# The first mixture's first layer with tokens stationary and 512 columns moving

## The edit

The stage for the first mixture becomes a function of its own, `stage_gated_experts`; the last mixture keeps `stage_experts`. In the first layer the tokens are stationary and a row of 512 weights of the expert moves; the hidden values come out with tokens on partitions, 512 features wide. The bias is one more product: a matrix that picks row e and row 32+e (made once by GpSimd in the token stage) by a table with the biases' high and low parts. The gate and the product are one instruction each over 256 columns, and TensorE then turns the fp32 activations, two transposes a block, before they are split. GpSimd copies no bias any more. The loops over the blocks of GpSimd and SyncE are unrolled. The table of biases is scaled and split by VectorE in the token stage, over 64 x 512. In the preparation for later stages, one 1 MB weight load shares the buffers of another and is issued later, by ScalarE.

```diff
+    def row_of(self, e, k):
+        at, n = 2 * k * self.NF * 128, KC * self.NF * 256
+        return [w[:].rearrange("p e k n -> p (e k n)").bitcast(mybir.dt.uint8)[:, bass.ds(e * n + at, 256 * self.NF)].bitcast(F16)
+                for w in (self.w1_hi, self.w1_lo)]
+    def pick(self, e):
+        return self.sel[:].rearrange("p e n -> p (e n)").bitcast(mybir.dt.uint8)[:, bass.ds(e * 256, 256)].bitcast(F16)
...
-            dve.tensor_scalar(m.b1[:, :, 0:m.NF // 2], m.b1[:, :, 0:m.NF // 2], WS, None,
-                              ALU.mult).then_inc(self.ready, 1)
+            dve.tensor_scalar(m.b1[:], self.b1[:], WS, None, ALU.mult).then_inc(self.ready, 1)
...
+        if m.gelu:
+            dve.scalar_tensor_tensor(m.b1[32:64], self.b1[32:64], WS, m.b1[32:64], ALU.mult,
+                                     ALU.subtract).then_inc(self.ready, 1)
...
+def stage_gated_experts(nc, core, m, d, prepare):
...
+                def first(n, e):
+                    p = n % 2
+                    pe.wait_ge(xb_ready, n + 1)
+
+                    need(pe, a_ready, n - 1)
+                    for k in range(KC):
+                        w_hi, w_lo = m.row_of(e, k)
+                        pe.matmul(ph[p][:], xb[p][:, k, :], w_hi, start=k == 0, stop=False)
+                        pe.matmul(ph[p][:], xb[p][:, KC + k, :], w_hi, start=False, stop=False)
+                        pe.matmul(ph[p][:], xb[p][:, k, :], w_lo, start=False, stop=False)
+                    pe.matmul(ph[p][:], m.pick(e), m.b1[:], start=False, stop=True).then_inc(h_ready, 1)
+
+                def flip(n):
+                    pe.wait_ge(a_ready, n + 1)
+
+                    need(pe, lo_ready, n)
+                    for f in range(FH):
+                        last = pe.transpose(pf[:, f, :], a[n % 2][:, f * 128:(f + 1) * 128], core.ident[:])
+                    last.then_inc(flipped, 1)
...
+                for n in range(N):
+                    if n + 3 < N:
+                        turn(n + 3)
+                    if n + 2 < N:
+                        e[n + 2] = expert(n + 2)
+                        first(n + 2, e[n + 2])
+                    if n + 1 < N:
+                        flip(n + 1)
+                    second(n, e[n])
+                    prepare.on_tensor(pe, n)
...
+                def open_gate(n):
+                    act.wait_ge(h_ready, n + 1)
+
+                    need(act, a_ready, n - 1)
+                    act.activation(gate[n % 2][:], ph[n % 2][:, H:2 * H], ACT.Gelu, scale=1.0 / WS).then_inc(gate_ready, 1)
+
+                def high(n):
+                    act.wait_ge(flipped, n + 1)
+
+                    need(act, y_ready, n - 1)
+                    act.activation(a_hi[n % 2][:], pf[:], ACT.Copy).then_inc(hi_ready, 1)
...
+                    dve.tensor_tensor(a[p][:], ph[p][:, 0:H], gate[p][:], ALU.mult).then_inc(a_ready, 1)
...
+                    dve.tensor_tensor(a_lo[n % 2][:], pf[:], a_hi[n % 2][:], ALU.subtract).then_inc(lo_ready, 1)
```

More of the change, by code:

```diff
@@ L134, with __init__ @@
 class Split:
-    def __init__(self, st, tag, loads):
+    def __init__(self, st, tag, loads, buf=None):
         self.loads = loads
-        self.buf = [st.sb(f"{tag}_{load[0]}_f32", list(load[1].shape)) for load in loads]
+        self.buf = buf or [st.sb(f"{tag}_{load[0]}_f32", list(load[1].shape)) for load in loads]
         self.landed = [st.sem(f"{tag}_{load[0]}_landed") for load in loads]
-        self.hi_done = st.sem(f"{tag}_hi")
+        self.hi_done, self.lo_done = st.sem(f"{tag}_hi"), st.sem(f"{tag}_lo")
     def load(self, sp):
@@ L153, in low @@
         dve.wait_ge(self.hi_done, n + 1)
-        dve.scalar_tensor_tensor(self.loads[n][3], self.buf[n][:], WS, self.loads[n][2], ALU.mult, ALU.subtract)
+        dve.scalar_tensor_tensor(self.loads[n][3], self.buf[n][:], WS, self.loads[n][2], ALU.mult, ALU.subtract).then_inc(self.lo_done, 1)
 class Ternary:
@@ L295, in __init__ @@
         self.d, self.w, self.g, FC = d, w, g, w.FC
-        self.s1 = Split(st, "s1", [(f"h{h}", d["s1"][:, h * 1024:(h + 1) * 1024], flat(w.s1_hi)[:, h * 1024:(h + 1) * 1024],
-                                    flat(w.s1_lo)[:, h * 1024:(h + 1) * 1024]) for h in range(2)])
         self.s2_f, self.gain = st.sb("s2_f", [128, FC, D]), st.sb("gain", [128, FC])
@@ L301, in __init__ @@
                           lambda dve, out, tot, inv: dve.tensor_scalar(out, tot, inv, 1e-6, ALU.mult, ALU.add), 1)
+        self.s1 = Split(st, "s1", [(f"h{h}", d["s1"][:, h * 1024:(h + 1) * 1024], flat(w.s1_hi)[:, h * 1024:(h + 1) * 1024],
+                                    flat(w.s1_lo)[:, h * 1024:(h + 1) * 1024]) for h in range(2)],
+                        [self.bg.buf[0][:, h * 1024:(h + 1) * 1024] for h in range(2)])
         self.b2_scaled = self.bg.neg[0:1, 0:2 * D].bitcast(F32)
@@ L310, in on_sync @@
             sp.dma_start(dst, src).then_inc(self.small, 16)
-        self.bg.load(sp, 0)
         sp.dma_start(self.g.lnw[:], d["ln_w"]).then_inc(self.ln, 16)
@@ L332, in on_scalar @@
                            ).then_inc(self.gained, 1)
+        if n == 12:
+            act.wait_ge(self.s1.lo_done, 2)
+            self.bg.load(act, 0)
         if n == 32:
@@ L513, in stage_tokens, with _ @@
         with nc.Block() as block:
+            @block.gpsimd
+            def _(pool):
+                mw.make_sel(pool)
             @block.sync
@@ L1203, in sb @@
             return ctx.enter_context(nc.sbuf_tensor(f"{self.name}_{name}", shape, dt))
-        self.b1 = sb("b1", [128, self.E, self.NF], F32)
+        if self.gelu:
+            self.b1, self.sel = sb("b1", [64, self.NF * 128], F16), sb("sel", [64, self.E, 128], F16)
+        else:
+            self.b1 = sb("b1", [128, self.E, self.NF], F32)
         self.router_hi, self.router_lo = (sb(n, [128, KC * self.E], F16) for n in ("router_hi", "router_lo"))
@@ L1246, in small_tiles @@
             self.gain = st.sb("gain", [128, m.E, m.FH])
+        if m.gelu:
+            self.b1, self.sel_made = st.sb("b1_f32", [64, m.NF * 128]), st.sem("sel_made")
         self.router = st.sb("router", [128, KC * m.E])
@@ L1263, in load_small @@
             sp.dma_start(self.gain[:].rearrange("p e f -> p (e f)"), d[m.name + "mult"]).then_inc(self.small, 16)
-        sp.dma_start(m.b1[:], d[m.name + "b1"]).then_inc(self.small, 16)
+        sp.dma_start(self.b1[:] if m.gelu else m.b1[:], d[m.name + "b1"]).then_inc(self.small, 16)
         sp.dma_start(self.router[:], d[m.name + "router"]).then_inc(self.small, 16)
@@ L1280, in high, with make_sel @@
         ins.then_inc(self.hi_done[b], 1)
+    def make_sel(self, pool):
+        m, made = self.m, Chain(pool, self.sel_made)
+        made.step(pool.memset(m.sel[:], 0.0))
+        for base in (0, -32):
+            made.step(pool.affine_select(out=m.sel[:], in_=m.sel[:], compare_op=ALU.not_equal, fill=1.0, base=base,
+                                         pattern=[[-1, m.E], [0, 128]], channel_multiplier=1))
     def scale_small(self, dve):
@@ L1296, in scale_small @@
                                  ALU.subtract).then_inc(self.ready, 1)
-        dve.wait_ge(self.ready, 4)
+        if m.gelu:
+            dve.scalar_tensor_tensor(m.b1[32:64], self.b1[32:64], WS, m.b1[32:64], ALU.mult,
+                                     ALU.subtract).then_inc(self.ready, 1)
+        dve.wait_ge(self.ready, 5 if m.gelu else 4)
     def low(self, dve, at):
@@ L1677, in _, with expert, turn, second @@
                 ch.step(dve.tensor_copy(m.ids[:], pids[:]))
-def stage_experts(nc, core, m, d, prepare=None):
+def stage_gated_experts(nc, core, m, d, prepare):
+    N, FH, H = m.blocks, m.FH, m.FH * 128
+    with Stage(nc, m.name + "x") as st:
+        two, three, four = range(2), range(3), range(4)
+        idx = [st.sb(f"idx{p}", [128, 1], U32) for p in four]
+        xg = [st.sb(f"xg{p}", [128, D]) for p in four]
+        xb = [st.sb(f"xb{p}", [128, 2 * KC, 128], F16) for p in two]
+        gate, a = ([st.sb(f"{n}{p}", [128, H]) for p in two] for n in ("gate", "a"))
+        a_hi, a_lo = ([st.sb(f"{n}{p}", [128, FH, 128], F16) for p in two] for n in ("ah", "al"))
+        yo, b2 = ([st.sb(f"{n}{p}", [128, D]) for p in two] for n in ("yo", "b2"))
+        pt = [st.ps(f"pt{p}", [128, 1024], F16) for p in two]
+        ph, py = ([st.ps(f"{n}{p}", [128, 512]) for p in two] for n in ("ph", "py"))
+        pf = st.ps("pf", [128, FH, 128])
+        idx_ready, gathered, turned = ([st.sem(f"{n}{p}") for p in four] for n in ("idx_ready", "gathered", "turned"))
+        b2_landed, stored = ([st.sem(f"{n}{p}") for p in two] for n in ("b2_landed", "stored"))
+        xb_ready, h_ready, gate_ready, a_ready, flipped, hi_ready, lo_ready, y_ready, y_out = (
+            st.sem(n) for n in ("xb_ready", "h_ready", "gate_ready", "a_ready", "flipped", "hi_ready", "lo_ready",
+                                "y_ready", "y_out"))
+        prepare = prepare(st)
+        with nc.Block() as block:
+            @block.gpsimd
```

(164 more changed lines are left out.)

## What the kernel has to compute

```python
def _L0_ffn_ref(x, gate_w, fc1_w, fc1_b, geglu_mult, fc2_w, fc2_b, ...):
    xt = x.reshape(-1, d)
    scores = softmax(xt @ gate_w.T)
    topk_w, topk_idx = top_k(scores, 3)
    topk_w = topk_w / (sum(topk_w) + 1e-20)
    h = einsum('td,efd->etf', xt, fc1_w) + fc1_b[:, None, :]
    xh, g = (h[..., :256], h[..., 256:])
    a = gelu(g, approximate=False) * xh * geglu_mult[:, None, :]
    yexp = einsum('etf,edf->etd', a, fc2_w) + fc2_b[:, None, :]
    y = einsum('etd,te->td', yexp, comb)
    ...
```

## Where the time went without the edit

| what | value |
|---|---|
| time, median of 3 runs | 1528.45 us (1528.3 to 1531.62) |
| the profiled execution | 1516.85 us, its span 1515.1 us |
| TensorE busy in the span | 1078.5 us (71%) |
| VectorE, ScalarE, GpSimd busy | 1060.7, 708.5, 502.0 us |
| mean granted TensorE clock | 0.832 of full |
| first-layer products of this stage | x1368, starting from 426.3 to 592.2 us |

### Its profile

The page is one execution under the profiler, slowest core; times in us unless marked ns, Lnnn a source line. Parts: engine busy times, 40 slices in busy tenths (PEclk is TensorE's granted clock), DMA queues, the critical chain, the costliest instruction groups (busy, mean ns, idle before and its releaser), DMA issues. The chain is left out here.

```text
span 1515.1 us, 31541 instructions
## 1 busy us (share of the span) xinstructions
PE 1078.5 (71%) x9872; PEld 753.6 (50%) x9872; DVE 1060.7 (70%) x2352; ACT 708.5 (47%) x1416; POOL 502.0 (33%) x643
## 2 busy tenths in 40 slices
PE   4605887775279998687666968267579996479991
PEld 2202232223268886355444765144456664468881
DVE  3967999998735653765986863778858886735553
ACT  4505655564245553324435742144348886334440
POOL 0051677774055542751001100000026665232204
PEclk9557899997589999896977978678759997589996
DMA  6600000001065454422000000000013332112214
GB/s 203 219 3 11 1 1 0 1 1 37 13 172 137 130 165 129 128 69 83 2 1 1 1 1 0 0 1 0 0 61 100 113 114 68 49 51 65 64 51 121
DMA packets 47766, 89.68 MB, mean 59 GB/s; under 512 B 8352, under 2 KB 34629, under 8 KB 46789
## 3 DMA queue, kind: packets, MB, share of 16 engines
q1 hardware_dynamic: 40578, 67.98, 14.3%
q0 software_dynamic: 6912, 18.88, 4.3%
q10 hardware_dynamic: 144, 1.05, 0.2%
HBM read 71.84 MB, written 16.04 MB: 58 GB/s over the span
## 5 line engine op out<-in xcount | busy, mean ns | idle before, releaser
L1039 POOL TENSOR_TENSOR scan_ch<-scan_hs,scan_ct 128x452 f32<-128x452 f32 x128 | 143.3, 1141 | 81.5 <-DVE scan_hs L1149 68.1
L1062 PE MATMUL scan_py<-scan_ch,ident 128*128 128x452 f32 x256 | 130.9, 600 | 41.0 <-POOL scan_ch L1039 31.1
L1149 DVE TENSOR_TENSOR_SCAN scan_hs<-scan_abar,scan_bx 128x452 f32<-128x452 f32 x128 | 132.9, 1079 | 0.8 <-ACT scan_abar L1111 0.5
L458 PE MATMUL m0x_ph<-m0x_xb,m_w_hi 128*128 128x128 f16 x456 | 99.2, 219 | 0.2
L459 PE MATMUL m0x_ph<-m0x_xb,m_w_hi 128*128 128x128 f16 x456 | 99.2, 219 | 0.0
L460 PE MATMUL m0x_ph<-m0x_xb,m_w_lo 128*128 128x128 f16 x456 | 98.7, 218 | 0.0
L1876 DVE TENSOR_SCALAR m3x_a<-m3x_ph,m3x_b 128x128 f32<-128x128 f32 x184 | 49.7, 343 | 69.0 <-ACT m3x_ah L1837 69.0
L1062 PEld LDWEIGHTS scan_py<-scan_ch,ident 128*128 128x128 f32 x256 | 40.6, 193 | 112.4 <-POOL scan_ch L1039 104.2
L1111 ACT ACTIVATE scan_abar<-ssm_dt,ssm_a 128x448 f32<-128x448 f32 x128 | 80.8, 638 | 23.8 <-DVE scan_hs L1149 22.1
L1873 DVE SCALAR_TENSOR_TENSOR m0x_a<-m0x_ph,m0x_b,m0x_gate 128x128 f32<-128x128 f32 x114 | 34.7, 346 | 70.9 <-ACT m0x_gate L1821 68.8
L1837 ACT ACTIVATE m3x_ah<-m3x_ph,m3x_b 128x128 f16<-128x128 f32 x184 | 50.1, 383 | 64.5 <-PE m3x_ph L460 60.4
(11 more groups left out here) (692 smaller groups left out, 3833.0 us busy)
## 6 DMA issues: line engine op xcount, KB each, us to landing
mha_wbuf<-m3w SPq DMA_DIRECT2D x32, 512.0 KB, 3.3
tok_wbuf<-m0w SPq DMA_DIRECT2D x15, 768.0 KB, 4.4
m0x_b<-m0b SPq DMA_DIRECT2D x57, 128.0 KB, 3.4
m_out<-m0x_yo SPq DMA_DIRECT2D x57, 128.0 KB
m3x_b<-m3b SPq DMA_DIRECT2D x23, 128.0 KB, 3.2
m_out<-m3x_yo SPq DMA_DIRECT2D x23, 128.0 KB, 1.7
m_rows<-m0r_parts SPq DMA_DIRECT2D x4, 448.0 KB
m_rows<-m3r_parts SPq DMA_DIRECT2D x4, 448.0 KB
```

Source lines behind the costliest of these rows:

```text
L458: pe.matmul(out, w_hi, x_hi, start=start, stop=False)
L1039: pool.tensor_tensor(ch[r][:], hs[r][:], ct[n % 2][:], ALU.mult).then_inc(weighed, 1)
L1062: pe.matmul(py[c][:, 0:GT], core.ident[:], ch[u % R][:], start=n == 0, stop=n == NS - 1).then_inc(summed, 1)
L1149: dve.tensor_tensor_scan(hs[u % R][:], abar[c][:, 0:GT], bx[u % R][:], 0.0, ALU.mult, ALU.add).then_inc(scanned, 1)
```

## Forecast, written ahead of the run

TensorE's stream was taken to bound the rewritten stage, about 2.91 us a block; 1.5 + 0.3 + 0.1 = 1.9 us would replace 2.01, about 6 us over 57 blocks, giving 1523 us, range 1514 to 1534.

## On the chip

The edit hardly moved the run time (-0.44%).

| | kernel before | changed kernel |
|---|---|---|
| median of 11 runs | 1528.45 us (1525.34 to 1534.98) | 1521.45 us (1515.4 to 1526.9) |
| ratio | | 0.9956, 95% interval 0.9943 to 0.9969 |
| profiled execution, its span | 1516.85, 1515.1 us | 1515.4, 1513.7 us |

The change takes 6.7 us off, between 4.7 and 8.7. The two profiles alone don't show this: their spans differ by 1.4 us, because the profile of before is of an execution 11.6 us under its median and the one of the changed kernel of an execution 6 us under its own.

A forecast was written before the change was run, and what follows sets the result against it.

The forecast's parts named there:

- TensorE alone sets the pace of the stage: First mixture's stage: TensorE busy 39.77 of 40 us at full clock, VectorE 23.55, ScalarE 20.71; shorter streams there don't set the end.
- 24 products should take 1.3 us, the rest is the stream's own: a change of address and weights at every third instruction: First layer before the change, per block: 128 columns occupy the array some 55 ns, so 2.01 us exceeds the products' 1.3 us.
- First layer with bias product: 7 x 0.22 = 1.5 us: Changed first layer, per block: six 512-column products of about 0.22 us, hiding address and weight steps, plus the bias product.
- The pair of fp32 transposes costs 0.25 to 0.3 us: TensorE, per block: two added fp32 transposes of the activations, judged from 287 ns for one of 113 columns.
- The hand-over costs up to 0.1 us: TensorE, per block: passing over to the pair of fp32 transposes adds up to 0.1 us.
- A block of 2.91 us therefore wins 0.11 us: Each block: first layer with transposes 1.9 us in place of 2.01; about 6 us over 57 blocks, between 2 and 12.
- VectorE's wider bias rows may cost 1 us in the token stage: Token stage: VectorE's scaling of the bias rows, now 512 wide, may add 1 us.
- The feared way to a slower kernel: Transposes wait or stand exposed, 0.55 us a block not 0.4; block 0.14 us longer, kernel 1537 us; chance of slower 0.19.

## Afterwards

### Why the prediction was right

The prediction was 1523 us, faster by some 5 to 6 us, in a range of 1514 to 1534; measured were 1521.45 us. The main cause: in the kernel before, TensorE's own stream had to work out the address of the expert's weights twice in every three short products, so the 24 products of a block took about 2 us where 24 with fixed addresses took 1.35; in the changed kernel the same arithmetic is hidden behind long products of 512 columns. The prediction named this loss and its size, though not the address alone. A block went from 2.97 us (160.1 us for 54 blocks, three profiles) to 2.86 us (154.55 us, two profiles): 5.6 of the 6.7 us.

- *TensorE alone sets the pace of the stage.* Right: from 480 to 520 us of the changed kernel it is busy for 40.00 of 40 us at the full granted clock of 1.00, and the shorter streams of VectorE and ScalarE gave nothing.
- *24 products should take 1.3 us, the rest is the stream's own: a change of address and weights at every third instruction.* Right in size, half right in cause. When the kernel before was made to take expert 0's first-layer weights for every block, so that no address has to be worked out there, a group of three products took 0.168 us instead of 0.22 to 0.23, 24 took 1.35 us, and the kernel ended 1% earlier (ratio 0.9895). From 440 to 580 us the kernel before has 380 arithmetic instructions of 32 ns for the 381 third products of its groups, the one with fixed addresses none. Weights are loaded for every product in both, so it is the address arithmetic in TensorE's stream and not the weights. The Trainium skill, "TensorE: Matmul & The Clock Gate", section "Back-to-back issue gap", gives 56 ns as the isolated gap at 128 columns and 216 at 512; by that rule the trace agrees, with 56 ns at fixed addresses and 215 ns in the changed kernel. The same section gives about 81 and 131 ns as the sustained spacing in a real kernel; this case differs from both, and the measured 56 and 215 ns decide.
- *First layer with bias product: 7 x 0.22 = 1.5 us.* Right for the pace: the six long products start 0.215 us apart. The bias product comes 0.10 us late, which is counted below.
- *The pair of fp32 transposes costs 0.25 to 0.3 us.* Right: 0.27 us, and 0.22 once the gap ahead of it was gone.
- *The hand-over costs up to 0.1 us.* This term was half of what it came to: it is two gaps of 0.10 us, one ahead of the bias product and one behind it. Instead of 1.9 us the first layer and its transposes take 1.98. The bias product uses 64 rows of the array, its neighbours 128; with the picking matrix and the biases padded to 128 rows both gaps went, an undisturbed block took 2.61 instead of 2.86 us (2.72 in the mean), and the kernel took 1512.62 us, some 18 us below before (ratio 0.9882, interval 0.9849 to 0.9915). The Trainium skill, "TensorEngine Tiling (Array Packing)", section "Key Properties", says that changing the tiling mode drains TensorE. If a product on 64 rows among products on 128 counts as such a change, which no run here shows by itself, the 0.10 us on either side of it agree with that.
- *A block of 2.91 us therefore wins 0.11 us.* It won 0.10, but from 2.97 to 2.86 us and not from 2.91 to 2.80 (its two parts, 2.01 and 0.91 us, add up to 2.92). The block that was read was a shorter one than the average of before, and what was missing in the hand-over was about as much. That the two misses of some 0.06 us cancelled is luck.
- *VectorE's wider bias rows may cost 1 us in the token stage.* The two instructions there took 0.41 and 0.68 us where one of 0.17 us stood before. The row numbers of the stage (the last thing VectorE makes before the first gather) come on average 1.2 us later (415.55 against 414.3 us), though single profiles of the unchanged kernel lie 1.2 us apart too.
- *Not in the sum:* the start and the end of the stage. The third block starts 1.4 us sooner after the row numbers (15.8 against 17.2 us) and the drain behind the last block is 0.9 us shorter. The start is two things against each other. The first product comes 4 us sooner in two profiles; GpSimd's unrolled gathers are the likely reason, since it came late again with GpSimd's loop put back, but in a third profile with unrolled gathers it came only 1 us sooner. Against that, the first two blocks take 7.0 us from the first product on, where they took 4.5. In both kernels the first block runs at the lower of the two clocks (in the changed one the granted clock is 0.50, 1.2 GHz, after a stretch in which TensorE was busy for 1.62 of 9.80 us, and long products start 0.43 us apart instead of 0.215). There the changed kernel's seven long products take 3.2 us where the 24 short ones took 2.8 with a turning of tokens behind them. With GpSimd's loop put back the third block started 19.4 us after the row numbers, later than in the kernel before. What shortens the drain was not tried.
- *The feared way to a slower kernel*, transposes standing exposed at 0.55 us and waiting for VectorE, did not come: 0.27 us, and no wait of TensorE for another engine between 440 and 580 us. It lies close behind, though. Once the gaps were closed, the transposes did wait for VectorE, 4.8 us in five blocks.

The 1 MB weight load that was moved out of the start of the stage plays no part that the runs can resolve: moved alone in the kernel before it gave 1.0002 (0.9981 to 1.0022), and put back as extra traffic in the changed kernel it left the first product where it was and the kernel no slower (0.9934 to before).

### What to carry to other kernels

When operands have addresses that are computed at run time, count the computed addresses, not only the columns: few long products hid the arithmetic here and many short ones showed it, even with the engine "busy" at 99%. Give an auxiliary product (biases, a picking matrix) the same rows as its neighbours; padding with zero rows closed both gaps here and brought at least as much in the blocks as the whole change did (7.5 against 5.6 us). Compare stages by landmarks inside them, since the spans of two single profiles differed by 1.4 us where the kernels differ by 6.7.

### What was not expected of the hardware

- One 64-row product among 128-row ones costs 0.20 us in gaps, as much as its own 0.215 us; its weights load begins 0.31 us after the start of the product before it, where the loads of its neighbours begin with that start.
- The gather of the second block's rows, issued 3.6 us after the row numbers in both, landed some 3 us later in one profile than in another: TensorE waited 2.2 us for it in the changed kernel and 5.2 us in the one with the padded bias, though both have the same code in this place. Why is open.
- The stage of the shared expert took between 91.7 and 104.0 us in eight profiles, without any change to its code. In the profile of the changed kernel VectorE (to 647.2 us) and ScalarE (to 648.6 us) stand still there for nearly 7 us after TensorE has finished the sums that they read next, at 640.6 and 641.9 us; TensorE works on until 646.5. What stops the two was not tried.
